# Four of the nine stack transfers of an attention item move from SyncE's queue to ScalarE's, with a new order of the steps

## The chip, the cores and the metric

The kernel runs on the eight cores of one Trainium2 chip, each with four of the 32 examples of the batch. The metric is the time of one execution in microseconds (us) on the device, that of the slowest core.

## What is computed

Each example has an image and a text. The image goes through a patch embedding and four small transformer layers, the text through a fixed tree encoding; both are joined, and a linear attention and a layer of experts follow.

```
patches = 14 x 14 patches of 16 x 16 x 3;  h = [cls, patches @ conv_w + conv_b] + pos      # 197 tokens, 128 wide
for each of 4 layers:
    q, k, v = layernorm(h) @ qkv_w + qkv_b                   # 8 heads of 16
    h = h + softmax(q k^T / 4) v @ proj_w + proj_b
    h = h + gelu(layernorm(h) @ fc1 + b1) @ fc2 + b2         # 256 wide
h = layernorm(h); h = concat(h, tree_encoding(x_txt))        # + 77 tokens = 274
h = h + joint(layernorm(h))      # l2-normed q and k, kv = sum over tokens of k*v, (q*kv) wo, relu MLP of 512
h = h + experts(layernorm(h))    # 8 experts of 256, the two best per token, weighted
```

## The kernel before

The program of each engine is a list of steps written out by hand, one block for each engine (TensorE, VectorE, ScalarE, GpSimd and SyncE; the code and this text also say pe, dve, act, pool and sp). The engines meet only through semaphores. A step is a small function that waits for what it needs and issues a few instructions.

An **item** is one image in one layer: item i is layer i // 4 of image i % 4, so sixteen items pass, and item i + 4 starts from the residual that item i leaves (`mlp_residual`, L690, then `first_statistics`, L613). The 197 tokens of an image lie as two halves of 99 rows (one is padding). Several items are in flight at once, and the written order interleaves their steps.

An item's steps: statistics (VectorE, L613), 1/sqrt (GpSimd, L561), norm (VectorE, L627), turned on TensorE (L833), scaled on ScalarE (L728), projected to queries and keys (L840). **High and low parts**: the scores need more precision than one pass in the rounded format fp32r gives, so ScalarE writes queries and keys rounded (`high_parts`, L738) and VectorE what the rounding left (`low_parts`, L636), into `parts`, two buffers that alternate. **Stacks**: nine DMAs copy these within SBUF to `qst` and `kst` (three buffers of each), so that high and low parts of 16 channels lie under one another in 96 rows, and one matmul sums high x high, low x high and high x low. SyncE issues them: `stack_high` (L548) waits for the high parts and a free buffer and issues two query transfers (L538) and four key transfers (L545); `stack_low` (L556) waits for the low parts and issues one and two. All nine count on `stacked[p]`.

Then come `scores_for_max` (L803, eight steps u, each a head pair and a half, first waiting for all nine transfers) and `maximum` (VectorE, L604); the maxima are turned (L896) and added as a guard row (`guard`, L770). `scores` (L789) writes one of two banks, and `exponential` (ScalarE, L711) frees it; `values` (L813) sums the values and the denominators; `one_over_denominators` (L720), `project_out` (L861), the residual (L667), the second norm (L681), its scaling (`second_scaled`, L747), `mlp_up`, `hidden` with GELU (L761), `mlp_down` and the residual follow. ScalarE loads the table of GELU and the table of exponential and logarithm once for each item (L755, L758). `high_parts(i)` also waits until the transfers of item i - 2 have read their buffer.

In front of the layers, images are loaded by SyncE (L150), copied into rows by ScalarE in right and left halves (L190, L198; the first left halves by VectorE, L206) and multiplied with the convolution's weights (`embed`, L356). `turn_small` (L372) turns small tensors and needs the biases that ScalarE has put side by side (L177); `spread_tokens` (L381) starts the tree encoding. Behind the layers come the joint attention and the experts; there SyncE spreads each image's expert shares through DRAM (`spread_shares`, L1312) and stores the result (`store`, L1320), for which the residual of the image two later waits (L1408).

Of the kernel before, what the change touches and what calls it, by code (L numbers as in the profile page):

```python
# [45 lines left out]
STACK_DMAS = 16 * 9  # L46
STACKS = 3
# [442 lines left out]
def make_layers(nc, C, J, M, A):  # L490
# [35 lines left out]
    stacked = [ph.sem(f"stacked{p}") for p in range(2)]  # L526

    def stack_rows(i):
        q = i % STACKS
        if i >= STACKS:  # L530
            sp.wait_ge(s_sum, 8 * (i - STACKS) + 8)
        else:
            sp.wait_ge(C.set_up, FIRST_REST + 2 * i + 1)
            sp.wait_ge(M.k_zero, 2 * i + 2)
# [385 lines left out]
    L.ph = ph  # L920
    L.stack_high, L.stack_low, L.first_rstd, L.second_rstd, L.add_projection_bias = stack_high, stack_low, first_rstd, second_rstd, add_projection_bias
# [12 lines left out]
    L.grammed, L.split_hi, L.split_lo, L.stacked, L.rstd = grammed, split_hi, split_lo, stacked, rstd  # L934
# [616 lines left out]
def build_program(nc, A, out):  # L1551
    weights_dram = nc.dram_tensor("weights_dram", (NB, NE, S), F32, kind="Internal").ap()
    with ExitStack() as ctx:
# [11 lines left out]
        with nc.Block() as block:  # L1565
            @block.sync
            def _(sp):
                M.load_convolution(1)
                M.load_convolution(0)
                M.load_first_image(0)  # L1570
                M.load_first_image(1)
# [18 lines left out]
                load_tail_weights(sp, C, A, 2)  # L1590
                L.stack_high(5)
                L.stack_low(5)
                L.stack_high(6)
                L.stack_low(6)
                load_tail_weights(sp, C, A, 3)
                L.stack_high(7)
                L.stack_low(7)
                load_tail_weights(sp, C, A, 4)
# [27 lines left out]
            def _(pool):  # L1626
# [6 lines left out]
                L.first_rstd(3)  # L1633
                L.second_rstd(0)
                M.later_turned_weights(1)
                L.add_mlp_bias(0)
                M.later_turned_weights(2)
                L.first_rstd(4)
                L.add_projection_bias(1)
# [3 lines left out]
                L.add_projection_bias(2)  # L1643
                M.later_turned_weights(3)
                L.add_projection_bias(3)
# [3 lines left out]
                L.add_projection_bias(4)  # L1649
                L.add_projection_bias(5)  # L1650
                L.second_rstd(3)
                L.add_projection_bias(6)
                L.add_mlp_bias(3)
                L.first_rstd(7)
                L.add_projection_bias(7)
                L.second_rstd(4)
                L.add_mlp_bias(4)
                L.first_rstd(8)
                L.second_rstd(5)
                L.add_mlp_bias(5)  # L1660
                J.fill_norms()
                L.first_rstd(9)
                L.second_rstd(6)
                L.add_mlp_bias(6)
# [3 lines left out]
                L.add_projection_bias(8)  # L1668
                L.add_mlp_bias(7)
                L.first_rstd(11)  # L1670
                L.low_expert_weights(1)
                X.number_experts()
                L.second_rstd(8)
                L.low_expert_weights(2)
                L.add_mlp_bias(8)
# [1502 lines left out]
```

## Time and profile before

| | before |
|---|---|
| median of 3 runs | 368.04 us (366.94 to 368.47) |
| the profiled execution | 368.52 us, of which the slowest core's span is 366.7 us |
| spans of the eight cores | 360.0 to 366.7 us |
| mean granted TensorE clock of that core | 0.959 |
| TensorE busy | 322.4 us, 88% of the span |
| VectorE, ScalarE, GpSimd busy | 273.8, 233.4, 110.3 us |

Busy times are those of the instructions that compute; waiting for semaphores and issuing DMAs are not among them. PE stands for TensorE, PEld for its weight loads, DVE for VectorE, ACT for ScalarE, POOL for GpSimd, SP for SyncE; SPq and ACTq are rows of DMAs issued by these two. L545 is line 545 of the kernel before.

### The profile page before, as it was taken

The page shows a single profiled execution, that of the slowest core. Times are in us where ns is not written, and L with a number is a line of the kernel's source. Part 1 is how long each engine was busy: PE and PEld are TensorE (multiplying, and loading weights), DVE is VectorE, ACT ScalarE, POOL GpSimd, SP SyncE. Part 2 cuts the span into 40 slices and gives each one's busy share as a digit, 9 for nine tenths or more (in the row PEclk, how much of TensorE's full clock was granted, in tenths as well). Part 3 has the DMA queues.
Part 4 walks back from the last instruction along what each step waited for, and adds up shares of the span by engine and source line. Part 5 has one row for each costly group of instructions (what it writes and reads, how often), then busy time and mean ns, then how long its engine had stood idle before and what let it go on. Part 6 is the DMA issues. An engine that isn't in the chain of part 4 may idle for free.

```text
span 366.7 us, 8104 instructions; the slowest of 8 cores (360.0 to 366.7 us)
## 1 busy us (share of the span) xinstructions
PE 322.4 (88%) x2879; PEld 259.5 (71%) x2879; DVE 273.8 (75%) x938; ACT 233.4 (64%) x438; POOL 110.3 (30%) x198
## 2 busy tenths in 40 slices
PE   0857989999999989988989998988879999999995
PEld 0846886766677667766776676766667889998994
DVE  7474647787787758768878786778693799989993
ACT  1748737878888898887887884864524334534431
POOL 4061000334323121355344521365660305010000
PEclk9996869999999999999999998999996999999998
DMA  6961374234414531112111220000000403051300
GB/s 125 135 85 50 103 168 136 79 111 120 108 63 144 136 95 48 55 34 70 46 50 41 69 63 7 3 2 1 2 0 1 125 1 124 2 140 35 105 16 17
DMA packets 31244, 24.88 MB, mean 68 GB/s; under 512 B 6103, under 2 KB 29885, under 8 KB 30691
## 3 DMA queue, kind: packets, MB, share of 16 engines
q1 hardware_dynamic: 30731, 24.18, 25.5%
q8 instruction: 23, 0.38, 0.5%
q10 hardware_dynamic: 472, 0.17, 0.3%
q14 instruction: 18, 0.15, 0.1%
HBM read 14.01 MB, written 0.60 MB: 40 GB/s over the span
## 4 chain that ended last, share of the span: by engine, by line
PE 35%; issue 27%; POOL 18%; DVE 15%; ACT 2%; SPq 1%; DMA 1%; POOLq 0%; DVEq 0%; ACTq 0%
PE bank L1484 6%; PE bank L1493 5%; PE bank L367 5%; POOL prep_ew_lo L602 3%; POOL att_rm L579 3%; POOL h L586 2%; POOL h L594 2%; PE bank L827 2%; POOL att_rs L569 2%; PE bank L1244 2%; PE bank L1237 2%; DVE att_xn L633 1%; DVE tail_ew L1088 1%; PE bank L810 1%; PE bank L848 1%
## 5 line engine op out<-in xcount | busy, mean ns | idle before, releaser
L611 DVE TENSOR_REDUCE att_negm<-bank 99x2 f32<-99x394 f32 x128 | 68.2, 560 | 19.4 <-PE bank L810 18.9
L717 ACT ACTIVATE att_E<-bank 99x396 f32<-99x396 f32 (+1 forms) x128 | 58.8, 499 | 14.7 <-PE bank L798 13.8
L810 PE MATMUL bank<-kst,qst 96*99 96x396 f32 x128 | 48.3, 407 | 7.4 <-DMA kst<-att_parts 6.5
L798 PE MATMUL bank<-qst,kst 104*99 104x198 f32 (+1 forms) x256 | 45.4, 280 | 1.3 <-ACT qst L777 0.3
L798 PEld LDWEIGHTS bank<-qst,kst 104*99 104x99 f32 (+1 forms) x256 | 34.6, 168 | 9.2 <-ACT qst L777 3.4
L810 PEld LDWEIGHTS bank<-kst,qst 96*99 96x99 f32 x128 | 20.6, 168 | 16.9 <-DMA kst<-att_parts 8.6
L566 POOL TENSOR_TENSOR att_ve<-att_mv,eps 99x2 f32<-99x2 f32 x16 | 4.4, 273 | 91.0 <-DVE att_mv L625 91.0
L827 PE MATMUL bank<-att_E,vblk 98*32 98x198 f32 (+1 forms) x512 | 28.3, 338 | 0.2 <-ACT att_E L717 0.2
L827 PE MATMUL bank<-att_E,oblk 98*32 98x198 f32 (+1 forms) x512 | 27.9, 335 | 0.0
L367 PE MATMUL bank<-emb_w,emb_rowed 112*98 112x128 f32 x128 | 23.3, 361 | 3.3 <-issue 1.9
L1445 ACT ACTIVATE tail_mid_hi<-layers_fc 128x548 fp32r<-128x548 f32 x21 | 13.8, 659 | 18.4 <-DVE layers_fc L1397 11.1
L367 PEld LDWEIGHTS bank<-emb_w,emb_rowed 112*98 112x98 f32 x128 | 22.4, 237 | 3.9 <-issue 3.6
L633 DVE TENSOR_SCALAR att_xn<-h,att_mv,att_rs 99x128 f32<-99x128 f32 x32 | 16.1, 648 | 8.7 <-POOL att_rs L569 8.7
L1484 PE MATMUL bank<-tail_u_hi,prep_ew_hi 128*128 128x274 f32 x64 | 21.5, 336 | 0.4 <-DVE layers_fc L1397 0.4
L777 ACT ACTIVATE qst<-bank 8x792 fp32r<-8x792 f32 x16 | 13.1, 819 | 12.5 <-PE bank L900 12.0
L759 ACT ACT_TABLE_LOAD x16 | 20.5, 1283 | 0.3
L756 ACT ACT_TABLE_LOAD x16 | 20.5, 1283 | 0.3
L1397 DVE SCALAR_TENSOR_TENSOR layers_fc<-bank,tail_eb,tail_spread 128x274 f32<-128x274 f32 x42 | 19.8, 495 | 0.7 <-PE bank L1484 0.6
L827 PEld LDWEIGHTS bank<-att_E,vblk 98*32 98x32 f32 (+1 forms) x512 | 13.6, 110 | 8.6 <-issue 2.6
L827 PEld LDWEIGHTS bank<-att_E,oblk 98*32 98x32 f32 (+1 forms) x512 | 14.1, 109 | 7.7 <-issue 3.7
L1493 PE MATMUL bank<-tail_mid_hi,prep_ew_hi 128*128 128x274 f32 x64 | 19.5, 304 | 0.0
L1484 PE MATMUL bank<-tail_u_lo,prep_ew_hi 128*128 128x274 f32 x64 | 18.8, 293 | 0.0
(219 smaller groups left out, 827.9 us busy)
## 6 DMA issues: line engine op xcount, KB each, us to landing
qst<-att_parts SPq DMA_DIRECT2D x48, 99.0 KB, 2.6
kst<-att_parts SPq DMA_DIRECT2D x96, 49.5 KB, 2.3
tail_spread<-weights_dram SPq DMA_DIRECT2D x4, 1096.0 KB, 5.8
emb_img<-in_x_dram SPq DMA_DIRECT2D x9, 196.0 KB, 5.4
tail_ew<-in_L_ffn_w_dram SPq DMA_DIRECT2D x1, 1024.0 KB
tail_ew<-in_L_ffn_w_dram SPq DMA_DIRECT2D x2, 512.0 KB
emb_img<-in_x_dram SPq DMA_DIRECT2D x6, 98.0 KB, 5.3
layers_w_qkv<-in_L_tok_qkv_w_dram SPq DMA_DIRECT2D x1, 576.0 KB
```

Of the source, the lines that this page charges most:

```text
L367: mm = pe.matmul(patch_bank[0:TP, c * D:(c + 1) * D], rowed[n % ROWED][:, x, c, :], w[:, x, :], start=(x == 0), stop=(x == HP - 1))
L611: dve.tensor_reduce(negm[p][:, c_, g::PAIRS], src, AX.X, ALU.max, negate=True).then_inc(maxed, 1)
L633: dve.tensor_scalar(xn[p][:, c_, :], h[:, n, c_, :], mv[p][:, c_, 0:1], rs[p][:, c_:c_ + 1], ALU.subtract, ALU.mult).then_inc(normed, 1)
L717: act.activation(E[c_][0:nk, g, :, :], score_bank[u % 2][0:nk, 0:2 * NTP].rearrange("p (j t) -> p j t", j=2), ACT.Exp, scale=HD ** -0.5).t ...
L756: act.preload_act_table_set("gelu_and_others")
L759: act.preload_act_table_set("natural_log_exp_and_others")
L798: mm = pe.matmul(score_bank[u % 2][0:nk, j * NTP:(j + 1) * NTP], kst[q4][0:GUARD + HEADS, j, g, c_ * CP:c_ * CP + nk], qst[q4][0:GUARD + H ...
L810: pe.matmul(max_bank[u % 2][0:CP, 0:2 * NTP], qst[q4][0:GUARD, g, c_ * CP:(c_ + 1) * CP], kst[q4][0:GUARD, :, g, :], start=True, stop=True ...
L827: mm = pe.matmul(pv_bank[32 * g:32 * g + 32, what * NTP:(what + 1) * NTP], lhs, E[c_][0:nk, g, j, :], start=(c_ == 0 and what == 0 and j = ...
L1397: dve.scalar_tensor_tensor(out=scaled[x % 3][:, f, :], in0=hidden_bank[f][:, 0:S], scalar=C.eb1[:, e, f:f + 1], in1=spread[n % 2][:, e, :] ...
L1484: mm = pe.matmul(hidden_bank[f][:, 0:S], C.ew1s[wp][:, e, f * 128:(f + 1) * 128], us[n % 2][xp][:, :], start=(m == 0), stop=(m == 2))
L1493: mm = pe.matmul(sum_bank[:, 0:S], C.ew2s[wp][:, e, f, :], mid[x % 3][xp][:, f, :], start=False, stop=(e == NE - 1 and f == 1 and m == 2))
```

## The change

The four key transfers of an item's high parts are issued by ScalarE, from a new step `stack_high_keys`, and count on a semaphore of their own, `keyed[p]`; the five others stay on SyncE. `high_parts` and the first `scores_for_max` of an item wait for both semaphores. The order of the steps is written anew on all engines. On ScalarE the new step stands behind one exponential after the item's high parts in eight of the items from 2 on, behind two in five, and behind `hidden` of an earlier item for item 4; for items 0 and 1 behind `left_halves` of an image.

```diff
-STACK_DMAS = 16 * 9
+STACK_DMAS, KEY_DMAS = 16 * 5, 16 * 4
...
-    stacked = [ph.sem(f"stacked{p}") for p in range(2)]
+    stacked, keyed = ([ph.sem(f"{n}{p}") for p in range(2)] for n in ("stacked", "keyed"))
...
-    def stack_keys(i, s, part):
+    def stack_keys(engine, i, s, part, done):
         p, q = i % 2, i % STACKS
         for j in range(2):
             r = 32 * s + HD * j
-            sp.dma_start(kst[q][r:r + HD, j, :, :].bitcast(F32), parts[p][64 * j:64 * j + 64, part, :].bitcast(F32))\
-              .then_inc(stacked[p], 16)
+            engine.dma_start(kst[q][r:r + HD, j, :, :].bitcast(F32), parts[p][64 * j:64 * j + 64, part, :].bitcast(F32))\
+                  .then_inc(done[p], 16)
+
+    def stack_high_keys(i):
+        act.wait_ge(hi, 2 * i + 2)
+        stack_rows(act, i)
+        for s in (1, 2):
+            stack_keys(act, i, s, K_HI, keyed)
 
     def stack_high(i):
         sp.wait_ge(hi, 2 * i + 2)
-        stack_rows(i)
+        stack_rows(sp, i)
         for s in (0, 2):
             stack_query(i, s, Q_HI)
-        for s in (1, 2):
-            stack_keys(i, s, K_HI)
 
     def stack_low(i):
         sp.wait_ge(lo, 2 * i + 2)
         stack_query(i, 1, Q_LO)
-        stack_keys(i, 0, K_LO)
+        stack_keys(sp, i, 0, K_LO, stacked)
...
         if i >= 2:
             act.wait_ge(stacked[p], STACK_DMAS * k)
+            act.wait_ge(keyed[p], KEY_DMAS * k)
...
         if u == 0:
             pe.wait_ge(stacked[p], STACK_DMAS * (k + 1))
+            pe.wait_ge(keyed[p], KEY_DMAS * (k + 1))
```

The order on SyncE, at the start and at the end:

```diff
+                M.load_first_image(0)
+                M.load_first_image(1)
                 M.load_convolution(1)
                 M.load_convolution(0)
-                M.load_first_image(0)
-                M.load_first_image(1)
...
-                for u in range(0, 3):
+                for u in range(0, 4):
                     X.spread_shares(u)
-                X.store(0)
-                X.spread_shares(3)
-                for u in range(1, 4):
+                for u in range(0, 4):
                     X.store(u)
```

The order on ScalarE, at the start and around item 7:

```diff
+                M.load_small()
                 M.load_positions()
-                M.load_small()
                 M.right_halves(0)
+                M.query_key_biases_by_side()
                 M.store_cls()
-                M.query_key_biases_by_side()
                 M.right_halves(1)
                 M.left_halves(1)
+                M.copy_squares(0)
                 L.first_scaled(0)
-                M.copy_squares(0)
+                M.right_halves(2)
                 L.high_parts(0)
                 M.left_halves(2)
-                M.right_halves(2)
+                L.stack_high_keys(0)
                 M.copy_squares(1)
                 L.first_scaled(1)
+                M.right_halves(3)
                 L.high_parts(1)
+                M.left_halves(3)
+                L.stack_high_keys(1)
...
                 L.hidden(3)
+                L.guard(5)
                 L.exponential_table(3)
-                L.guard(5)
+                L.exponential(5, 0)
+                L.exponential(5, 1)
                 L.one_over_denominators(4)
-                for u in range(0, 3):
-                    L.exponential(5, u)
+                L.exponential(5, 2)
+                L.exponential(5, 3)
                 L.first_scaled(7)
-                L.exponential(5, 3)
                 L.exponential(5, 4)
+                L.exponential(5, 5)
                 L.high_parts(7)
-                L.exponential(5, 5)
                 L.exponential(5, 6)
+                L.stack_high_keys(7)
                 L.second_scaled(4)
+                L.exponential(5, 7)
                 L.gelu_table(4)
                 L.hidden(4)
```

And on TensorE at the start:

```diff
+                M.turn_small()
                 M.spread_tokens()
                 M.embed(0, 0)
                 M.embed(0, 1)
-                M.turn_small()
                 M.tree_round(0)
                 M.embed(1, 0)
                 L.turn_first(0)
+                M.embed(1, 1)
                 L.project_in(0)
-                M.embed(1, 1)
                 M.tree_round(1)
                 M.embed(2, 0)
                 L.turn_first(1)
-                M.tree_round(2)
+                M.embed(2, 1)
                 L.project_in(1)
-                M.embed(2, 1)
                 L.scores_for_max(0, 0)
```

In the layers, TensorE's new order also sets the first `scores_for_max` of the next item ahead of `scores(i, 0)` in many items, and VectorE and GpSimd have steps exchanged in the same manner. No arithmetic is changed.

## Rows read from the trace of the kernel before

**Rows 1.** SyncE's queue in order of time: start us, us, line, transfer, count.
```profile
67.85 1.23 SPq L538 DMA_DIRECT2D qst<-att_parts  x2
...
140.87 1.21 SPq L538 DMA_DIRECT2D qst<-att_parts  x2
142.13 3.19 SPq L545 DMA_DIRECT2D kst<-att_parts  x4
145.36 0.60 SPq L538 DMA_DIRECT2D qst<-att_parts  x1
146.00 1.24 SPq L545 DMA_DIRECT2D kst<-att_parts  x2
...
152.97 3.66 SPq L545 DMA_DIRECT2D kst<-att_parts  x4
...
157.32 1.24 SPq L545 DMA_DIRECT2D kst<-att_parts  x2
...
166.60 2.52 SPq L545 DMA_DIRECT2D kst<-att_parts  x4
...
213.03 1.21 SPq L538 DMA_DIRECT2D qst<-att_parts  x2
```

**Rows 2.** Busy time by stretch: length, PE, PEld, DVE, ACT, POOL, clock, DMA.
```profile
67.85:213.03 145.18, 134.19 (x1413) 99.24 (x1406) 111.70 (x351) 122.00 (x231) 54.46 (x106) 1.00 0.27 79
...
213.03:366.70 153.67, 140.18 (x1091) 118.05 (x1089) 122.57 (x463) 71.92 (x152) 40.61 (x59) 0.96 0.13 38
...
140.00:160.00 20.00, 19.26 (x216) 13.69 (x214) 14.33 (x47) 18.70 (x33) 5.60 (x10) 1.00 0.20 63
```

**Rows 3.** DMA issues of the page: count, KB each, median us to landing.
```profile
kst<-att_parts SPq DMA_DIRECT2D x96, 49.5 KB, 2.3
```

**Rows 4.** VectorE in order of time: the low parts of items 9 and 10, and a residual.
```profile
141.30 0.74 DVE L640 SCALAR_TENSOR_TENSOR att_parts<-bank,layers_by_column,att_parts 128x198 fp32r<-128x198 f32 x2
...
145.35 0.42 DVE L694 TENSOR_TENSOR h<-bank,h 99x256 f32<-99x256 f32 x1 [0.30 <-PE bank L892]
...
154.81 0.74 DVE L640 SCALAR_TENSOR_TENSOR att_parts<-bank,layers_by_column,att_parts 128x198 fp32r<-128x198 f32 x2
```

**Rows 5.** Who waited for whom, 67.85 to 213.03: total us, times, longest.
```profile
PE bank L810 <- DMA kst<-att_parts: 4.8, 7, 0.8
...
ACT att_E L717 <- PE bank L798: 5.2, 13, 1.0
```

**Rows 6.** Both queues at the start, in order of time, and ACT's first table load.
```profile
0.74 1.28 ACT L2156 ACT_TABLE_LOAD   x1 [0.74 <-PEq L3164]
0.77 0.55 ACTq L168 DMA_DIRECT2D emb_tok<-in_x_txt_dram  x1
...
2.33 5.89 SPq L161 DMA_DIRECT2D emb_img<-in_x_dram  x9
...
5.66 0.32 ACTq L175 DMA_DIRECT2D emb_small<-in_L_tok_qkv_b_dram  x1
```

**Rows 7.** ACT in order of time, high parts of item 9 and two exponentials.
```profile
140.10 0.74 ACT L744 ACTIVATE att_parts<-bank,layers_by_column 128x198 fp32r<-128x198 f32 x2 [0.25 <-PE bank L848]
140.73 0.89 ACT L717 ACTIVATE att_E<-bank 98x396 f32<-98x396 f32 x2
```

**Rows 8.** ACT and PE in the first 35 us, in order of time.
```profile
11.24 2.34 PE L389 MATMUL bank<-emb_tf,ident 4*77 4x77 f32 x16
...
13.02 1.53 ACT L196 ACTIVATE emb_rowed<-emb_img 48x784 f32<-48x784 f32 x1 [0.96 <-DMA emb_img<-in_x_dram]
...
15.65 0.73 ACT L180 ACTIVATE emb_by_side<-emb_small 4x128 f32<-4x128 f32 x2
...
31.09 2.95 ACT L204 ACTIVATE emb_rowed<-emb_img 48x784 f32<-48x784 f32 x2
```

**Rows 9.** The end: SyncE's fourth spread, and image 2's residual on VectorE.
```profile
337.01 0.35 SPq L1318 DMA_DIRECT2D tail_spread<-weights_dram  x1
...
350.94 0.67 DVE L1415 TENSOR_TENSOR tail_acc<-bank,h 99x128 f32<-99x128 f32 x3
```

More of the change, by code:

```diff
@@ L1804, in _ @@
                 L.second_norm(1)
-                L.maximum(3, 4)
                 L.low_parts(4)
-                M.text_rows()
-                for u in range(5, 8):
+                for u in range(4, 8):
                     L.maximum(3, u)
@@ L1816, in _ @@
                 L.maximum(4, 1)
+                L.second_norm(2)
                 L.maximum(4, 2)
-                L.second_norm(2)
+                L.maximum(4, 3)
                 L.low_parts(5)
-                for u in range(3, 7):
+                for u in range(4, 7):
                     L.maximum(4, u)
@@ L1854, in _ @@
                 L.first_statistics(8)
+                L.maximum(7, 0)
                 L.first_norm(8)
-                L.maximum(7, 0)
                 L.softmax_divided(5)
@@ L2178, in _ @@
                 M.copy_squares(4)
+                L.exponential(0, 0)
+                L.exponential(0, 1)
                 L.first_scaled(2)
-                for u in range(0, 4):
+                for u in range(2, 6):
                     L.exponential(0, u)
                 L.high_parts(2)
-                for u in range(4, 8):
-                    L.exponential(0, u)
+                L.exponential(0, 6)
+                L.exponential(0, 7)
+                L.stack_high_keys(2)
                 L.guard(1)
@@ L2187, in _ @@
                 L.exponential(1, 0)
+                L.exponential(1, 1)
                 L.first_scaled(3)
-                for u in range(1, 4):
+                for u in range(2, 5):
                     L.exponential(1, u)
                 L.high_parts(3)
-                L.exponential(1, 4)
+                L.exponential(1, 5)
+                L.stack_high_keys(3)
+                L.exponential(1, 6)
+                L.exponential(1, 7)
                 L.second_scaled(0)
-                L.exponential(1, 5)
                 L.gelu_table(0)
@@ L2306, in _ @@
                 L.one_over_denominators(8)
-                for u in range(0, 3):
+                for u in range(0, 4):
                     L.exponential(9, u)
                 L.first_scaled(11)
-                L.exponential(9, 3)
                 L.exponential(9, 4)
+                L.exponential(9, 5)
                 L.high_parts(11)
-                L.exponential(9, 5)
                 L.exponential(9, 6)
+                L.stack_high_keys(11)
+                L.exponential(9, 7)
                 L.second_scaled(8)
@@ L2431, in _ @@
                 J.turned_attention(2)
+                J.hidden(2, 0)
                 X.expert_rows(1)
-                for u in range(0, 4):
+                for u in range(1, 4):
                     J.hidden(2, u)
                 X.high_parts(0, 0)
+                X.second_over_first(1)
                 X.high_parts(0, 1)
-                X.second_over_first(1)
                 J.copy_m(3)
@@ L2464, in _ @@
                 X.experts_summed(1)
-                X.high_parts(2, 0)
                 X.turned_shares(3)
-                for u in range(1, 8):
+                for u in range(0, 8):
                     X.high_parts(2, u)
@@ L2568, in _ @@
                 L.scores_for_max(3, 0)
-                L.scores(2, 0)
                 L.scores_for_max(3, 1)
-                L.scores(2, 1)
-                L.turn_first(4)
-                L.scores(2, 2)
+                for u in range(0, 3):
+                    L.scores(2, u)
                 L.project_out(1)
@@ L2879, in _ @@
                 L.scores_for_max(13, 6)
-                L.mlp_up(11)
+                L.turn_second(11)
                 L.values(12, 1, 0)
                 L.scores_for_max(13, 7)
-                L.mlp_down(11)
+                L.mlp_up(11)
                 L.turn_maxima(13)
                 L.values(12, 1, 1)
+                L.mlp_down(11)
                 L.scores(13, 0)
                 L.scores(13, 1)
+                for u in range(0, 3):
+                    L.scores_for_max(14, u)
+                L.scores(13, 2)
@@ L2910, in _ @@
[L2910 to L2923 removed]
+                L.scores(13, 6)
@@ new lines, in _ @@
+                L.scores_for_max(14, 6)
+                L.scores_for_max(14, 7)
+                L.scores(13, 7)
+                L.values(13, 0, 0)
+                L.values(13, 0, 1)
+                L.values(13, 1, 0)
+                L.turn_maxima(14)
+                L.values(13, 1, 1)
+                L.turn_second(12)
+                L.scores(14, 0)
+                L.project_values(14)
+                L.scores(14, 1)
+                L.scores_for_max(15, 0)
+                L.scores_for_max(15, 1)
```

1026 lines of the change are left out of this document (509 added, 517 removed).

## The prediction

> **What bounds the kernel now.** I read SyncE's queue in order of time first, then the busy times by stretch, then the waits. Sixteen items (4 layers by 4 images) pass through the layers; SyncE starts the high transfers of item 3 at 67.85 us and those of item 15 at 213.03 us [rows 1], so an item takes 145.18 / 12 = 12.10 us. In that stretch TensorE is busy 134.19 us, ACT 122.00, VectorE 111.70 [rows 2]: per item 11.18, 10.17 and 9.31 us. TensorE leads and idles 0.92 us per item; ACT idles 1.93. The clock is granted in full there (1.00, the 2.4 GHz level), so it is no term. After 213.03 us come 153.67 us of joint attention and experts, TensorE busy 140.18 [rows 2]; no stack transfer is left there.
>
> What the change aims at is the latency of an item's stacks. For item 9, SyncE issues two query transfers from 140.87, four high key ones (3.19 us), a low query and two low key ones, ending at 147.24 [rows 1]; a transfer lands 2.3 us from its issue [rows 3]. But the low parts were written by 142.04 [rows 4], and the queue came to them only at 145.36. TensorE's waits show how little of this is seen: 4.8 us in 7 waits for key stacks between items 3 and 15 [rows 5], 0.40 us per item. VectorE adds an item's last residual at 145.35 [rows 4], and its next step is the statistics of the item four later: four items form a loop, so latency saved inside it can be worth a quarter of itself per item.
>
> **The change part by part.** *Removed from SyncE:* four issues per item, 64 in all, 0.63 us each (2.52 us for four in the quiet case; 3.19 and 3.66 us for items 9 and 10 [rows 1]). SyncE then reaches the low parts when it has issued two queries: item 9's last issue would end at 142.04 + 1.9 = 143.9 instead of 147.24, 3.3 us sooner. Item 10's low parts came only at 155.55 [rows 4], so its last issue moves from 158.56 [rows 1] to 157.4, 1.1 us sooner. I take the mean, 2.2 us.
>
> *Added to ACT:* two or three semaphore waits and four issues per item. No row shows such an SBUF-to-SBUF transfer issued by ACT. The nearest rows: ACT's own twelve issues at the start, of small tensors, 0.77 to 5.98 us, 0.43 each; and the same transfer on SyncE, 0.63 each [rows 1, 6]. I take 0.63, the same work; four cost 2.52 us, bounds 1.74 and 3.66. Below zero is excluded, as an issue frees nothing on ACT. What of it is hidden? The table load at 0.74 runs for 1.28 us while the first issues go on beside it [rows 6], so an issue overlaps what was handed over to ACT before it; what is queued behind it waits, as I read a queue taken in order. The new order puts one exponential (0.45 us each in pairs [rows 7]) between the high parts and the issues for most items, two for five of them; and the issues wait for the high parts, the activation just ahead of that exponential. So 0.45 us is covered and 2.07 us is a hole in ACT. Queued behind it are an exponential and the second norm's scaling, both of which TensorE needs: its two score banks come free only by exponentials, and up, down and the residual of the four-item loop hang on the scaling. For items 0 and 1 an image copy of 2.95 us [rows 8] lies between, which hides the issues wholly.
>
> ACT then needs 10.17 + 2.07 = 12.24 us of every 12.10. That is the argument: with no other idle moment it is 0.14 us per item too long. ACT's densest 20 us hold 18.70 us of work, 93.5% [rows 2]; at that density an item would take 12.24 / 0.935 = 13.09, 0.99 more. I take 0.4, below the middle, since stacks that land sooner let TensorE work ahead while ACT issues. Thirteen periods from item 2 to 15: +5.2 us (bounds 1.8 and 12.9).
>
> The page "DMA: Bandwidth & Descriptors" of the Trainium skill (section "Issuing engines are not separate DMA queues") says that issuing from several engines only saves sequencer time, usually small beside the transfer. By that the gain is at most the issue time, and nothing is won in transfer.
>
> *Two more waits* (keyed on ACT before high parts, on TensorE before an item's first maximum): the transfers waited for are those waited for before; no price.
>
> *The start.* The first image is issued 1.59 us sooner, at 0.74 instead of 2.33 [rows 6]. But TensorE's new first step turns the small tensors, which need ACT's biases by side. They now follow the first right halves, which ended at 14.55, and take 0.73 [rows 8]: 15.28, less 1.59 gives 13.7, where TensorE spread the tokens from 11.24 [rows 8]: 2.5 us late. Against that, the copies of images 2 and 3 and the second half of image 1's embedding are moved ahead of items 0 and 1. I cancel one against the other: 0, bounds -2.5 and +2.5.
>
> *The end.* The first store goes behind the fourth spread, to about 337.4 [rows 9]. The only one to wait for it is the residual of image 2 at 350.94 [rows 9], 13 us later; nothing, and if the cover were gone, one landing of 2.3 us. The other exchanges of steps in the order (weights on SyncE and POOL, TensorE's joint part) I price at 0, bounds -2 and +2: TensorE idles 13.49 us after 213.03 [rows 2], in many short waits.
>
> **Sum.** Against the profiled execution, 368.5 us (span 366.7 plus 1.8): 368.5 + 5.2 + 0 + 0 = 373.7. It stands 0.5 above the median of 368.04, so 373.2.
>
> **Rivals.** *A faster loop.* ACT's hole falls into its 1.93 us of idle time, and the stacks' 2.2 us sooner shorten the four-item loop: 0.55 us per item, 7.2 us in thirteen, capped by TensorE's 0.92 idle and, more likely, by the 4.8 us that it waited for stacks. That gives -5: 363.0. For it: ACT waited for TensorE's scores (5.2 us in 13 waits [rows 5]), idle time that a hole can take over; an issue on ACT may be nearer 0.43, which leaves 10.17 + 1.29 = 11.46, below the period. Against it: the 0.63 of the same transfer.
>
> *Gain and loss cancel:* the hole exactly fills the idle time and the sooner landing only fills TensorE's old waits: 368.0.
>
> *The queues take turns.* If the two engines' issues excluded one another, the keys would land no sooner, and ACT would stand for two of SyncE's issues as well: 10.17 + 2.07 + 1.26 = 13.50, 1.4 per item, 18 us: 386. Against it: while ACT issued its twelve, SyncE's nine took 5.89 us, 0.65 each [rows 6], not the sum of both. The Trainium skill's "Perfetto Trace Analysis" (section "DMA Instruction — HWDGE (DVE, Sync)") says that the descriptor generator is locked for exclusive use; the trace disagrees so far.
>
> **How the numbers follow.** A difference of 0.5%, 1.8 us, is about what a measurement of this kernel can tell from none. ACT-bound, 373: 0.41. Faster loop, 363: 0.37. Cancelled: 0.16. Turns: 0.06, left outside the range. Slower is 0.47. The range, 361 to 381, reaches from the faster loop with the 2 us that the end may give (361.0) to the ACT-bound case with its upper bound (368.0 + 12.9 = 380.9). The ACT-bound case's own range is 370 to 381 (368.0 + 1.8, and the upper bound).
>
> **What would show it.** In the profile after: ACT's queue with 64 more issues of about 0.6 us each; a hole of about 2 us in ACT behind the exponential that follows an item's high parts; ACT's idle time put down to issue, not to TensorE; 12.5 us between the high transfers of successive items; the last low issue about 2 us sooner after the high parts; TensorE's waits for key stacks gone and waits for exponentials, or for the second scaling, in their place. Tokens spread from about 13.7. Wrong: a period at or under 11.9, ACT issues of 0.4 us, or ACT activations going on beside all four issues.

## The result, and the profile after

The kernel after takes 385.4 us (median of four, 384.8 to 386.5), the kernel before on the same chip 368.25 (366.9 to 369.1): ratio 1.047, 95% interval 1.043 to 1.051. The forecast was 373.2 with a range of 361 to 381, so the size was missed by 12 us, and the time lies outside the range; of its sides, slower was the likelier one (0.47). Some executions of any of these kernels fall into a slower state of the chip, with a lower granted clock on some cores (two of the kernel after did, 387.4 and 404.8 us), and the times here leave them out, while the expectations recorded before each experiment quote medians over all executions, which differ by up to 3 us.

The busy times of the layers and of what follows, cut at the same transfers as in [rows 2] (columns as there):

```profile
68.80:233.06 164.26, 143.34 (x1423) 104.36 (x1419) 111.60 (x350) 122.09 (x232) 50.25 (x95) 0.96 0.33 69
233.06:384.70 151.64, 137.65 (x1084) 117.51 (x1079) 121.49 (x463) 71.02 (x150) 42.65 (x64) 0.97 0.14 39
```

An item takes 164.26 / 12 = 13.69 us instead of 12.10: 19.1 us in twelve items, a little more than the whole difference of the two profiled executions (386.5 and 368.5 us). The start is 0.95 us longer (68.80 for 67.85), the part behind the layers 2.0 shorter (151.64 for 153.67). ScalarE and VectorE work as long as before. TensorE is busy 9.2 us longer with the same work, and it idles 20.9 us instead of 11.0. So the loss has two halves, idle time and longer work. Of the longer work the clock explains the larger part: it is granted at 0.96 instead of 1.00, which is some 6.6 us of a stretch of 164; what the other 2.6 are was not looked into.

ScalarE and the two DMA queues around item 8 (start us, us, then what; in brackets the idle time before and what ended it):

```profile
134.12 0.74 ACT L749 ACTIVATE att_parts<-bank,layers_by_column 128x198 fp32r<-128x198 f32 x2 [0.24 <-PE bank L854]
134.75 0.50 ACT L721 ACTIVATE att_E<-bank 98x396 f32<-98x396 f32 x1
134.89 2.47 ACTq L545 DMA_DIRECT2D kst<-att_parts  x4
137.41 0.50 ACT L721 ACTIVATE att_E<-bank 98x396 f32<-98x396 f32 x1 [2.16 <-issue]
```
```profile
134.89 2.89 SPq L538 DMA_DIRECT2D qst<-att_parts  x3
137.82 1.21 SPq L545 DMA_DIRECT2D kst<-att_parts  x2
```

The hole is there as forecast: an exponential runs beside the first issue, and ScalarE then stands for 2.16 us. SyncE's last issue ends at 139.03, 4.2 us behind the high parts' end at 134.86. In the mean of items 3 to 15 it ends 4.0 us behind them, and 6.5 us in the kernel before: 2.4 us sooner, where 2.2 was forecast. But the transfers take longer (the page's list of DMA issues, the last figure is the median from issue to landing, us):

```profile
qst<-att_parts SPq DMA_DIRECT2D x48, 99.0 KB, 3.5
kst<-att_parts ACTq DMA_DIRECT2D x64, 49.5 KB, 3.7
kst<-att_parts SPq DMA_DIRECT2D x32, 49.5 KB, 3.3
```

2.3 us was a key transfer's [rows 3], so about 1 us of what was gained at the issue is given back in flight. By the landings in the trace, an item's stacks are whole 6.8 us behind its high parts instead of 8.1 (means of items 3 to 15): 1.3 us sooner. The waits between items 3 and 15 (total us, times, longest):

```profile
ACT att_E L721 <- PE bank L803: 11.3, 11, 2.3
ACT att_E L721 <- issue: 6.9, 3, 3.0
ACT att_zT L757 <- issue: 6.8, 3, 2.7
...
PE bank L889 <- ACT att_zT L757: 4.6, 10, 1.0
...
PE bank L816 <- DMA kst<-att_parts: 1.7, 2, 1.3
```

TensorE's named wait for key stacks has gone from 4.8 us to 1.7 [rows 5], and the wait for the second scaling (L757) has come. But one wait ahead of the first maxima product, 2.57 us long, has no releaser named, and the next rows show that it is a wait for keys too. ScalarE's idle time is put down to TensorE (11.3 us) as well as to issuing, where the prediction expected issuing alone. The longest idle time of TensorE is around 90 us (first TensorE in order of time, then the stretches):

```profile
87.74 0.85 PE L833 MATMUL bank<-att_E,oblk 98*32 98x198 f32 x16
91.16 0.53 PE L816 MATMUL bank<-kst,qst 96*99 96x396 f32 x1 [2.57 <-issue]
```
```profile
89.00:90.50 1.50, 0.00 (x0) 0.00 (x0) 0.85 (x3) 1.16 (x3) 0.27 (x1) 1.00 1.20 229
90.50:92.00 1.50, 0.84 (x4) 0.87 (x5) 0.39 (x2) 0.00 (x0) 0.00 (x0) 0.76 0.31 67
92.00:94.00 2.00, 2.00 (x13) 1.96 (x12) 0.39 (x2) 1.41 (x3) 0.00 (x0) 0.50 0.04 8
94.00:96.00 2.00, 2.00 (x14) 1.81 (x12) 1.51 (x7) 1.49 (x4) 0.71 (x2) 0.83 0.00 0
```

TensorE idles for 2.57 us; then the granted clock is 0.76, then 0.50 (1.2 GHz), and in the stretch from 94 us on it is on its way back to 1.00 (2.4 GHz). The first maxima product after the gap takes 0.53 us where it takes 0.34 otherwise. The bracket says "issue", so it names no releaser, but this is item 4, whose keys stand behind `hidden` and were issued late: ScalarE issued the last three from 85.41 to 87.31, and the trace has their last landing at 91.07 us.

This is one case in three. Between items 3 and 15 the slowest core's clock is at 0.50 for 13.7 us in all, and the other 10.2 us stand behind shorter idle times, in which TensorE waits for VectorE's norm:

```profile
173.91 0.59 PE L843 MATMUL bank<-ident,att_xn 99*128 99x99 f32 x2 [1.21 <-DVE att_xn L637]
189.58 0.39 PE L843 MATMUL bank<-ident,att_xn 99*128 99x99 f32 x2 [1.13 <-DVE att_xn L637]
```
```profile
172.00:173.00 1.00, 0.71 (x5) 0.49 (x4) 0.59 (x1) 0.76 (x3) 1.00 (x2) 1.00 0.00 0
173.00:174.50 1.50, 0.59 (x4) 0.59 (x5) 1.50 (x4) 0.36 (x1) 1.50 (x4) 0.56 0.00 0
174.50:176.00 1.50, 1.50 (x10) 1.50 (x9) 0.85 (x3) 0.91 (x2) 0.65 (x1) 0.50 0.00 0
```

### The profile page after: what moved, and what is told of

Its sections match the earlier page's. It is cut to its first block, busy times and chain, and to the rows that moved or that the text cites. A ratio compares the mean times of both kernels' runs of the same rounds, so it can differ in the third digit from the quotient of the medians.

```text
span 384.7 us, 8110 instructions; the slowest of 8 cores (376.1 to 384.7 us)
## 1 busy us (share of the span) xinstructions
PE 327.9 (85%) x2879; PEld 264.0 (69%) x2879; DVE 272.8 (71%) x938; ACT 233.3 (61%) x438; POOL 107.9 (28%) x198
## 4 chain that ended last, share of the span: by engine, by line
PE 34%; issue 27%; POOL 13%; DVE 11%; DMA 4%; ACT 4%; SPq 3%; ACTq 2%; POOLq 0%; DVEq 0%
PE bank L1491 6%; PE bank L1500 5%; PE bank L1251 3%; DMA kst<-att_parts 3%; PE bank L367 2%; POOL att_rm L583 2%; POOL prep_ew_lo L606 2%; ACTq L545 2%; POOL att_rs L573 2%; PE bank L1244 2%; POOL h L598 2%; POOL h L590 2%; PE bank L816 2%; DVE att_xn L637 1%; DMA emb_img<-in_x_dram 1%
## 5 line engine op out<-in xcount | busy, mean ns | idle before, releaser
L803 PE MATMUL bank<-qst,kst 104*99 104x198 f32 (+1 forms) x256 | 51.6, 302 | 5.9 <-ACT qst L782 3.8
L803 PEld LDWEIGHTS bank<-qst,kst 104*99 104x99 f32 (+1 forms) x256 | 39.7, 186 | 12.2 <-ACT qst L782 4.7
L570 POOL TENSOR_TENSOR att_ve<-att_mv,eps 99x2 f32<-99x2 f32 x16 | 3.4, 210 | 101.5 <-DVE att_mv L629 101.5
L1452 ACT ACTIVATE tail_mid_hi<-layers_fc 128x548 fp32r<-128x548 f32 x21 | 13.7, 659 | 18.1 <-PE bank L1500 9.3
L698 DVE TENSOR_TENSOR h<-bank,h 99x256 f32<-99x256 f32 x16 | 6.8, 423 | 22.8 <-PE bank L898 22.7
L367 PE MATMUL bank<-emb_w,emb_rowed 112*98 112x128 f32 x128 | 19.2, 316 | 1.6 <-ACT emb_rowed L204 1.4
L367 PEld LDWEIGHTS bank<-emb_w,emb_rowed 112*98 112x98 f32 x128 | 18.1, 200 | 2.0 <-issue 1.5
L1500 PE MATMUL bank<-tail_mid_hi,prep_ew_hi 128*128 128x274 f32 x64 | 19.1, 299 | 0.0
L898 PE MATMUL bank<-layers_fc,att_mid 128*99 128x128 f32 x128 | 17.4, 279 | 2.0 <-ACT att_mid L772 1.6
L1491 PE MATMUL bank<-tail_u_hi,prep_ew_lo 128*128 128x274 f32 x64 | 18.8, 294 | 0.0
## 6 DMA issues: line engine op xcount, KB each, us to landing
kst<-att_parts ACTq DMA_DIRECT2D x64, 49.5 KB, 3.7
kst<-att_parts SPq DMA_DIRECT2D x32, 49.5 KB, 3.3
```

Of the source, the lines that this page charges most:

```text
L367: mm = pe.matmul(patch_bank[0:TP, c * D:(c + 1) * D], rowed[n % ROWED][:, x, c, :], w[:, x, :], start=(x == 0), stop=(x == HP - 1))
L803: mm = pe.matmul(score_bank[u % 2][0:nk, j * NTP:(j + 1) * NTP], kst[q4][0:GUARD + HEADS, j, g, c_ * CP:c_ * CP + nk], qst[q4][0:GUARD + H ...
L898: mm = pe.matmul(out_bank[0:CP, c_ * D:(c_ + 1) * D], mid[p][:, f, c_ * CP:(c_ + 1) * CP], C.fc2[:, l, f, :], start=(f == 0), stop=(f == 1))
L1491: mm = pe.matmul(hidden_bank[f][:, 0:S], C.ew1s[wp][:, e, f * 128:(f + 1) * 128], us[n % 2][xp][:, :], start=(m == 0), stop=(m == 2))
L1500: mm = pe.matmul(sum_bank[:, 0:S], C.ew2s[wp][:, e, f, :], mid[x % 3][xp][:, f, :], start=False, stop=(e == NE - 1 and f == 1 and m == 2))
```

## The experiments

Three theories were set against one another: A, ScalarE's hole is the loss; B, the new order itself is; C, two queues side by side make transfers land late, and that is the loss. Lines of the profile carry the line numbers of each run's own kernel.

**1. The new order, all nine transfers on SyncE.**

```diff
     def stack_high(i):
...
             stack_query(i, s, Q_HI)
+        for s in (1, 2):
+            stack_keys(sp, i, s, K_HI, keyed)
```

> The new order on every engine, but all nine transfers of an item issued by SyncE. Theory A (ScalarE stands while it issues, about 2.1 us for each item): without issues on ScalarE the time falls back to 366 to 374 us and the period of an item to 12.0 to 12.5 us. Theory B (the order itself costs the time): 382 to 390 us. Theory C (two queues at once make each transfer land later, 3.7 instead of 2.3 us): landings at 2.3 us again, and time as in A; it is told from A by the other runs.

400.4 us, ratio 1.089 (1.085 to 1.092): slower than the kernel after, and above the figure of every theory. Its stretch, and its waits:

```profile
66.18:244.33 178.15, 152.05 (x1423) 115.21 (x1424) 112.66 (x354) 123.47 (x232) 51.40 (x101) 0.88 0.22 64
```
```profile
PE bank L815 <- DMA kst<-att_parts: 19.4, 10, 3.0
```

So the new order needs the keys sooner than SyncE alone brings them. The written order says why: between `project_in(i)` and the first `scores_for_max(i, 0)` TensorE has 8.3 us of work in the kernel before and 7.0 in the kernel after (mean of items 3 to 15, its busy time between these rows, put at the full clock). The new order thus asks for the stacks 1.3 us sooner, which is all that the kernel after wins in their landing.

**2. The move alone, in the order of before.** `high_parts` notes the item, and the next `exponential` issues its keys; for items 0 and 1 they stand behind image copies.

```diff
+        if i >= 2:
+            due.append([i, 1])
...
+        if due:
+            due[0][1] -= 1
+            if due[0][1] == 0:
+                stack_high_keys(due.pop(0)[0])
```

> The order of before, with the four high key transfers issued by ScalarE, from item 2 on behind the first exponential that follows the high parts. Theory A: 380 to 392 us, period 13.4 to 14 us, a hole of 2.1 us in ScalarE per item. Theory B: within 4 us of before (364 to 372 us). Theory C: landings of 3.3 to 3.7 us and a time of 372 to 390 us.

410.6 us, ratio 1.118 (1.114 to 1.121), well above A's 380 to 392 and C's 372 to 390. A hole of the same size costs 43 us here, against 17 for move and order together. The stretches around a hole (ScalarE stood from 144.59 to 146.78, TensorE idled 1.66 us until 148.22):

```profile
147.50:148.20 0.70, 0.00 (x0) 0.01 (x1) 0.00 (x0) 0.68 (x3) 0.00 (x0) 0.78 1.18 146
148.20:150.20 2.00, 1.98 (x9) 1.50 (x13) 0.00 (x0) 1.46 (x2) 0.00 (x0) 0.50 0.64 79
150.20:153.20 3.00, 3.00 (x35) 1.53 (x35) 0.57 (x1) 1.75 (x3) 0.00 (x0) 0.50 0.00 0
153.20:155.00 1.80, 1.80 (x12) 1.80 (x11) 0.00 (x0) 1.48 (x4) 0.00 (x0) 0.58 0.00 0
155.00:160.00 5.00, 3.78 (x28) 3.03 (x28) 4.81 (x20) 3.93 (x8) 1.64 (x4) 1.00 0.00 0
```

**3. Two of the four keys on ScalarE, order of before** (`for s in (2,)` in `stack_high_keys`, `s = 1` on SyncE).

> The order of before, with two of the four high key transfers on ScalarE (those of rows 64 to 95), two on SyncE. Theory A: the hole is 1.26 less 0.45 us, about 0.8 us instead of 2.1, so under half of the loss: 370 to 377 us. Theory B: 364 to 372 us. Theory C: landings between 2.3 and 3.7 us, loss of about half.

376.5 us, ratio 1.024 (1.021 to 1.028): half the issues, a fifth of the loss.

**4. Nine on SyncE and four more from ScalarE into a spare tile, order of before.**

```diff
+                act.dma_start(spare[r:r + HD, :, :], parts[p][64 * j:64 * j + 64, K_HI, :].bitcast(F32)).then_inc(keyed[p], 16)
```

> The order of before with all nine transfers on SyncE, and four more on ScalarE for each item, of the same size and source but into a spare tile that nobody reads. They cannot bring the stacks sooner; they cost ScalarE its issues and the DMA engines their traffic. Theory A: 380 to 392 us, as with the keys moved. Theory B: 364 to 372 us. Theory C: landings above 3 us, and the stacks land later than before by 1 to 2 us, seen as longer waits of TensorE for kst. The extra transfers change no output.

411.1 us, ratio 1.119 (1.116 to 1.122), the same as the move alone, and above A's figure as that was. An item's stacks are whole 8.2 us behind its high parts here and 6.4 in the move alone. So stacks that come 1.8 us sooner win nothing that shows in this order (this run has four transfers more, which may hide a little); the loss is in the issuing, A or C.

**5. A copy in place of the issues**: no added transfer, ScalarE busy as long.

```diff
+        act.activation(spare[:, :, :], C.ident[:, :].unsqueeze(1).broadcast_to([128, 17, 128]), ACT.Copy)
```

> The order and the nine transfers on SyncE of the kernel before; where the kernel with four extra transfers had ACT issue them, ACT instead copies 2176 columns of a constant into a spare tile, once per item, which I take at 2.0 us; no transfer is added, and the outputs are those of before. Theory A (ScalarE standing still for 2 us behind the first exponential is the whole cost, made large by TensorE's clock): about as slow as the four extra transfers, 400 to 415 us, with the granted clock near 0.92 and landings at 2.3 us. Theory C (transfers of a second queue beside SyncE's, which land at 3.3 us instead of 2.3, make the loss): 365 to 380 us. Between them, 380 to 400: both have a share, and the difference to 411 is that of the transfers.

401.2 and 401.8 us, against 368.9: A's figure. The copy took 2.03 us, landings stayed at 2.3:

```profile
133.34 0.50 ACT L725 ACTIVATE att_E<-bank 98x396 f32<-98x396 f32 x1
133.72 2.03 ACT L554 ACTIVATE att_spare<-ident 128x2176 f32<-128x2176 f32 x1
135.64 0.51 ACT L725 ACTIVATE att_E<-bank 98x396 f32<-98x396 f32 x1
```

So 33 of the 43 us come without any added transfer: A. The remaining 10 can be the hole's length (from one exponential to the next 2.30 us here, 2.70 in the move alone, against 0.39 without a hole) or the landings; this run doesn't say.

**6. Order of before, keys issued behind the load of the GELU table.**

```diff
         act.preload_act_table_set("gelu_and_others")
+        if due and due[0][0] == i + 3:
+            stack_high_keys(due.pop(0)[0])
```

> Before's order; the four keys' high parts issued on ACT, but right behind the load of the Gelu table (1.3 us) of the item three before, instead of behind the first exponential. The table load is an instruction that ACT's queue runs while issues go on, as at the start of the kernel. Theory A: if about half of the issue time is hidden behind the table load, the hole is 1.2 us instead of 2.1 and TensorE's idle stays under that which drops the clock: 375 to 395 us, granted clock over 0.95. If the load hides nothing (the issues are placed later as well), as with the move alone: 405 us or more. Theory C predicts the same as the move alone, 405 to 415, as the two queues run side by side all the same.

384.8 us, ratio 1.042 (1.036 to 1.048). The issues go on beside the table load:

```profile
138.84 1.28 ACT L768 ACT_TABLE_LOAD   x1
138.94 1.88 ACTq L546 DMA_DIRECT2D kst<-att_parts  x3
```

`hidden` then waits 10.9 us in 10 times for them, 1.1 each instead of 2.2. Landings are as late as in the move alone (3.3 us), so C would have left 411. The hole changed in place as well as in length, and this run doesn't tell the two apart.

**7. The kernel after, keys behind the GELU table from item 3 on.**

> The kernel after with one thing changed: from item 3 on, the issues of the four keys stand behind the load of the Gelu table instead of behind the exponential that follows the high parts. Theory A: the hole becomes shorter by what the table load hides (up to 1.28 us per item), 13 items, so up to 16 us less than 387 if every hole is on the path: 372 to 385. But the keys are issued later by one to three ACT steps, so TensorE may wait for them; if this counts more, 388 to 395 with rows of TensorE waiting for kst. Theory C: no change, 385 to 389.

386.6 and 388.8 us: no clear change. A's first figure is missed, its second (388 to 395) is met by one of the two executions, and both lie in the 385 to 389 that C named for no change, so this run decides nothing. What fits A is that the gain of a shorter hole and the loss by later keys cancel: ScalarE's last key issue ends 5.0 us behind the high parts instead of 3.0.

**8. The kernel after, two of four keys on ScalarE.**

> The kernel after with two of an item's four high key transfers (those of rows 64 to 95) on ACT and the other two back on SyncE. Theory A: the hole is 0.8 us instead of 2.0, the clock stays at 0.98 or more, and the low parts are issued 1.2 us later than in the kernel after: 370 to 380 us. Theory B (the new order itself is the loss, TensorE waiting for stacks whenever they land later): between the 387 of the kernel after and the 400 of the new order with all on SyncE, so 388 to 396.

385.1 us, ratio 1.042 (1.037 to 1.048). Neither theory's figure. The landings are 2.6 us (SyncE's keys) and 3.2 (ScalarE's), and between 68 and 240 us TensorE waits 11.6 us in 10 times for `kst`: B's mechanism at a smaller size.

**9. The copy cut to 1024 columns** (1.07 us in its row), order of before.

> As the kernel with the dummy copy of 2.0 us on ACT behind the first exponential (402.6 us, 34 more than before), but the copy has 1024 columns instead of 2176, which I take at 1.0 us. If the loss goes in proportion to the hole: half of it, 385 us. If it is made by TensorE's clock falling once its idle time gets long (the theory), a hole of 1.0 us stays below that for most items: 370 to 378 us, with a granted clock of 0.97 or more. If the loss came from anything per item that the copy's length does not set, over 390.

377.2 us, ratio 1.024 (1.018 to 1.031). Half the hole costs 8 us, the whole one 33. The two stretches, first with 1.07 us, then with 2.03:

```profile
71.41:222.28 150.87, 135.72 (x1413) 98.98 (x1406) 112.36 (x351) 132.13 (x243) 54.45 (x106) 1.00 0.27 76
```
```profile
75.23:244.16 168.93, 143.13 (x1412) 103.23 (x1406) 112.27 (x350) 143.67 (x243) 53.84 (x104) 0.95 0.23 68
```

With 1.07 us an item takes 12.57 us and the clock is whole; with 2.03 it takes 14.08 and the clock is 0.95. The second microsecond costs 1.51 per item, of which 0.62 is TensorE's slower work and 0.89 its idle time (25.8 against 15.2 us).

**10. The move alone, with TensorE's idle time filled.**

```diff
     def mlp_up(i):
+        if i >= 1:
+            for _ in range(8):
+                pe.matmul(qk_bank[:, 2 * NTP:2 * NTP + 112], C.ident[:, :], C.ident[:, 0:112], start=True, stop=True)
         pe.wait_ge(z_ready, i + 1)
```

> The kernel with the move alone in before's order (411.7 us), with one addition: from item 1 on, TensorE runs eight matmuls of 112 columns of a constant (about 0.15 us each, 1.2 us at full clock) into unused columns of a bank just ahead of its wait for the second scaling, where it idles 1.66 us while ACT issues. They add nothing to the outputs. If the clock's fall after that idle time is a large part of the loss (the theory): the fall is gone, granted clock from 0.92 to 0.97 or more, and in spite of 15 x 1.2 us more work the kernel gets faster, 390 to 403 us. If the clock is a mere symptom and ACT's 2 us per item are the cost: 411 or more, up to 430 as the added work falls on the path.

420.0 us, ratio 1.140 (1.132 to 1.148): not the theory's 390 to 403, but in the 411 to 430 expected if the clock is a mere symptom. The filler was mis-sized: eight matmuls took 2.04 us, not 1.2. So 15 x 2.04 = 30.6 us of work were added, and the time grew by 9. The total therefore doesn't decide between the two. What the run shows, it shows place by place. Where the filler met the idle time (148.80, filler, then `mlp_up`) the clock stayed; in the next item the idle time fell ahead of it, 2.36 us behind ScalarE's issues, and the clock dropped in spite of the filler:

```profile
148.80 2.04 PE L898 MATMUL bank<-ident 128*128 128x112 f32 x16
150.68 0.85 PE L901 MATMUL bank<-att_zT,layers_fc 128*128 128x198 f32 x4
...
163.50 0.43 PE L812 MATMUL bank<-qst,kst 104*98 104x198 f32 x2 [2.36 <-ACT att_E L724]
...
166.26 1.56 PE L901 MATMUL bank<-att_zT,layers_fc 128*128 128x198 f32 x4
```
```profile
148.80:151.00 2.20, 2.20 (x22) 2.20 (x19) 0.43 (x1) 1.89 (x4) 0.00 (x0) 1.00 1.16 137
...
165.00:166.30 1.30, 1.30 (x9) 1.30 (x9) 0.12 (x1) 0.16 (x1) 0.00 (x0) 0.55 0.00 0
166.30:168.00 1.70, 1.70 (x6) 1.27 (x5) 0.00 (x0) 0.14 (x1) 0.00 (x0) 0.50 0.00 0
```

`mlp_up` takes 0.85 us at the one level and 1.56 at the other. With the idle time filled the clock stays up at this place; that filling it pays was not shown.

**11. Order of before, keys of items 3 to 15 on GpSimd's queue**, which has time to spare.

```diff
+        engine = act if i < 3 else pool
+        engine.wait_ge(hi, 2 * i + 2)
...
                 L.add_mlp_bias(6)
+                L.stack_high_keys(9)
```

> Before's order; from item 3 on the four keys' high parts are issued on GpSimd's queue, behind the MLP bias of the item three before, with semaphores of their own; items 0 to 2 issue them on ACT as in the kernel with the move alone. ACT has no hole for 13 of 16 items, but a second queue's transfers still run beside SyncE's. Theory A (ACT's hole and the clock): near the kernel before, 365 to 376 us if GpSimd's issues are as cheap as the others' (0.6 us), more where they delay GpSimd's reciprocal roots. Theory C (a second queue beside makes all landings late, and this costs): 385 us or more with qst and kst landings at 3.3 us or more and TensorE waiting for kst.

369.9 us, ratio 1.004 (1.001 to 1.007). A fits, and C falls for this order: the keys land in 3.2 and 3.7 us, as late as in the kernel after (the queries, at 2.8, do not), TensorE has no named wait for `kst` left, and the period is what it was:

```profile
72.64:217.76 145.12, 136.49 (x1414) 101.59 (x1406) 110.54 (x349) 121.74 (x231) 77.99 (x149) 0.98 0.34 79
```
```profile
qst<-att_parts SPq DMA_DIRECT2D x48, 99.0 KB, 2.8
kst<-att_parts POOLq DMA_DIRECT2D x52, 49.5 KB, 3.2
kst<-att_parts SPq DMA_DIRECT2D x32, 49.5 KB, 3.7
```

**12. The new order with those keys on GpSimd's queue**, behind the MLP bias, and **14**, one step sooner, behind the second reciprocal root.

> The kernel after with the four keys' high parts of items 3 to 15 issued on GpSimd's queue (behind the MLP bias of the item three before) instead of ACT's. If ACT's hole is what the new order lost, and GpSimd can issue at 0.6 us each, this is the version that the change aimed at: 360 to 372 us. But the keys are issued some 2 us later than on ACT, and TensorE waits for them in the new order whenever they are late: if that wins, 380 to 400 us with TensorE's waits for kst as the largest.

> The kernel after with all four keys' high parts of items 3 to 15 on GpSimd's queue, behind the second reciprocal root instead of the MLP bias: about 1.5 us sooner than the 382.5 us version, and no hole in ACT. If lateness of the keys is what that version lost: TensorE's 13 us of waits for kst fall below 6 and the time to 370 to 378. If not: 380 or more, and the new order has another loss that neither ACT's hole nor the keys explain.

378.2 and 380.7 us, ratio 1.031 (1.023 to 1.040), and 377.2, ratio 1.023 (1.017 to 1.029). The first is between its two figures (360 to 372, 380 to 400). The intervals overlap, so what one step sooner is worth is not shown. Even the sooner one, with no hole in ScalarE, waits for keys:

```profile
67.96:224.49 156.53, 138.54 (x1427) 102.20 (x1423) 110.82 (x352) 122.76 (x232) 75.94 (x147) 0.98 0.35 73
```
```profile
PE bank L828 <- DMA kst<-att_parts: 7.8, 7, 3.4
```

The sooner one's time is in the expected 370 to 378, its waits are not under 6. Its stacks are whole 6.8 us behind the high parts, as in the kernel after. Against the kernel before it is 0.94 us per item longer: the new order's own loss, with stacks as early as the change brings them and no hole.

**13. The new order, two keys on ScalarE and two on GpSimd's queue.**

> The kernel after with the four keys' high parts of items 3 to 15 split: the two for rows 64 to 95 on ACT, the two for rows 32 to 63 on GpSimd's queue, behind the second reciprocal root of the item three before (about 1 us sooner than in the run with all four on GpSimd). All four are then issued early and ACT's hole is 0.8 us. If the new order is good once ACT's hole is short and no key is late: 362 to 374 us, with TensorE's waits for kst under 5 us. If the new order waits for kst whatever queue issues them: 378 to 386, as with two on SyncE (384.7) or all on GpSimd (382.5).

379.1 us, ratio 1.028 (1.021 to 1.035): in the second figure, 378 to 386, with 6.4 us of waits for `kst`. The order is not made good by early keys and a short hole.

**15. Experiment 14 with the 2.04 us copy on ScalarE** where the kernel after issues keys.

> As the run with all four keys on GpSimd behind the second reciprocal root, and at the places where the kernel after has ACT issue them, ACT copies 2176 columns of a constant into a spare tile (2.04 us measured in before's order). The outputs are those of before. The difference to that run is the price of ACT's hole in the new order, where it cost 34 us in before's order. If the new order places its work round the hole (the theory, from 411.7 for the move alone against 387 for the kernel after): 5 to 20 us more than that run. If the hole costs the same in any order: 30 us or more.

376.9 us, ratio 1.020 (1.015 to 1.025): nothing more than without it, less than the 5 to 20 expected.

```profile
67.53:223.74 156.21, 139.82 (x1428) 101.30 (x1431) 111.34 (x352) 143.46 (x244) 76.03 (x147) 0.99 0.31 73
```
```profile
PE bank L836 <- DMA kst<-att_parts: 2.8, 3, 1.1
```

The hole takes the place of waits for keys (7.8 us without it, 2.8 with it). The written order fits: between `project_in(i)` and `mlp_up(i - 3)` TensorE has 3.8 to 3.9 us of work instead of 2.9 (counted as above), so it has something to do while ScalarE stands. That this is the reason is argued from the count; no run changed it alone. No version tried is faster than the kernel before.

## Why the prediction missed

The layers' periods side by side (item 3 to item 15, each kernel's own profile; idle is the stretch less TensorE's busy time):

| order | keys' high parts from | ScalarE stands | period, us | TensorE idle | clock | kernel, us |
|---|---|---|---|---|---|---|
| before | SyncE | no | 12.10 | 11.0 | 1.00 | 368 |
| before | GpSimd | no | 12.09 | 8.6 | 0.98 | 370 |
| before | SyncE | copy, 1.07 | 12.57 | 15.2 | 1.00 | 377 |
| before | SyncE | copy, 2.03 | 14.08 | 25.8 | 0.95 | 402 |
| before | ScalarE | issues | 15.32 | 32.4 | 0.90 | 411 |
| new | SyncE | no | 14.85 | 26.1 | 0.88 | 400 |
| new | GpSimd, soon | no | 13.04 | 18.0 | 0.98 | 377 |
| new | GpSimd, soon | copy, 2.04 | 13.02 | 16.4 | 0.99 | 377 |
| new | ScalarE (after) | issues | 13.69 | 20.9 | 0.96 | 385 |

Three terms of the prediction failed: the new order, which it put at 0; the hole's price, which it took from an average; and the clock, which it called no term. What follows goes through the steps in the prediction's own terms.

- *Four issues on ACT, 0.63 each, 0.45 covered by an exponential, a hole of 2.07 us.* Right: 0.60 each, a hole of 2.16.
- *Other exchanges of steps 0, bounds -2 and +2.* This is the largest miss. The new order asks for the stacks 1.3 us sooner, and with early stacks and no hole it still costs 7 to 9 us (experiment 14: 377.2 against 369.8 by the medians, ratio 1.023), 0.94 us per item. With SyncE as the only issuer it costs 33 (experiment 1). The work between producer and consumer could have been counted in the listing.
- *"I take 0.4" per item for the hole.* The step that failed is the way to the price, ScalarE's overlong sum (12.24 us of 12.10) taken as an average that the rest of the item could even out. In the kernel after, ScalarE as the issuer costs 0.65 us per item more than GpSimd (13.69 less 13.04), 9 to 10 us of the kernel's 17, which lies inside the term's bounds of 1.8 to 12.9. But nothing in the argument depended on the order, and in the order of before the same issues cost 3.22 us per item: the hole has a place, and what it costs depends on the work that TensorE has left there.
- *"The clock is granted in full there, so it is no term."* This failed too. It was true of the kernel before and not of the kernel after: 0.96, some 6.6 of the 19.1 us. In the sum it is part of the two terms above, not a third beside them.
- *Landings taken unchanged, stacks 2.2 us sooner.* The last issue is 2.4 us sooner, the landing only 1.3 (3.3 to 3.7 us of flight for 2.3).
- *The start 0, the end 0.* +0.95, inside the bounds, and -2.0, at their edge. The tokens were spread from 12.90 us (13.7 forecast), and the store of image 0 at 355.31 still lay 13.5 us ahead of the residual that waits for it.
- *The rivals.* The faster loop asked for the stacks to be worth 5 us; in the order of before they were worth nothing that shows (experiments 2 and 4), and ScalarE's idle time did not absorb the hole, as the case of gain and loss cancelling needed too. Taking turns gave 386, near the time, but that is luck, as its mechanism isn't there: ScalarE's four issues took 2.47 us, no longer than four alone, while SyncE issued three beside them, which took 2.89 us for some 1.8 alone. In flight, though, the queues do slow one another. The Trainium skill, "DMA: Bandwidth & Descriptors" (section "Issuing engines are not separate DMA queues"), says that transfers of all issuers interleave on the same engines and only issue time is saved. By that rule the move gains nothing in flight, and the trace agrees: 3.7 us after, 2.3 before [rows 3].

What stays open: why issuing on ScalarE costs about 10 us more than a copy of 2.04 us, in either order (43 against 33 in the order of before; 17 against 7 in the new one, each less the kernel before on its chip). Both a hole some 0.4 us longer and later landings were there; experiment 11 speaks against the landings in the order of before, and nothing separates them in the new one.

## What to carry to other kernels

An issue is cheap only on an engine that nobody waits for at that moment: in the order of before the same keys cost 43 us on ScalarE behind an exponential, 16 behind a table load and 1 on GpSimd. Price a stall at its place, by the work that the waiting engine still has queued, and allow for TensorE's clock falling behind the idle time that the stall makes. When a change brings a new order, count from the listing how much work lies between a producer and its consumer before and after; here that count shows that the 1.3 us won in the landing were spent by the new order.

## What the hardware showed

The price of a hole is far from straight: in the order of before 1.07 us cost 8 us and 2.03 cost 33. One ingredient is a clock at 0.50 behind TensorE's idle time: on the slowest cores not once between items 3 and 15 with the shorter copy, and for 17.1 us with the longer one.

The length of the single idle time does not settle whether the clock falls. In the kernel after it fell behind 1.13 us; in experiment 5 the same instruction stands behind the same 1.26 us of idle time on two cores, and on the first the clock stayed at 1.00, on the second it fell to 0.50 (first core 7, then core 5):

```profile
150.03 0.91 PE L897 MATMUL bank<-att_zT,layers_fc 128*128 128x198 f32 x4 [1.26 <-ACT att_zT L766]
```
```profile
146.96 1.57 PE L897 MATMUL bank<-att_zT,layers_fc 128*128 128x198 f32 x4 [1.26 <-ACT att_zT L766]
```

And SBUF-to-SBUF transfers of 49.5 KB that land in 2.3 us when one queue issues all nine take 3.2 to 3.7 us when a second queue, ScalarE's or GpSimd's, issues four of them at the same time.
